# The first expert group of the last mixture written into the last two recurrent steps

**Profile.** One profiled execution on the slowest core, in us unless ns is written; L12 is line 12 of the kernel. 1 busy time (PEld: TensorE's weight loads), 2 busy tenths in 40 slices (PEclk: granted clock), 3 DMA queues, 4 the chain that ended last, 5 costly groups with the idle time before them and its releaser, 6 DMA issues.

```text
span 988.8 us, 11329 instructions
## 1 busy us (share of the span) xinstructions
PE 935.9 (95%) x3178; PEld 487.0 (49%) x3178; DVE 644.1 (65%) x1281; ACT 451.0 (46%) x745; POOL 104.7 (11%) x89
## 2 busy tenths in 40 slices
PE   7999999999999999998999988999999998789998
PEld 2566656665666656665444533333333333234443
DVE  3556566555755666554544576999999999336665
ACT  3533243442433243431001326888888887562222
POOL 0000000000000000000000010424233333220000
PEclk9999999999999999999999999999999999888999
DMA  9200000000000003002555120000000000013333
GB/s 351 95 1 1 1 1 4 1 1 1 3 0 0 0 1 88 1 1 62 135 146 149 48 59 1 0 1 0 1 0 1 0 0 1 0 38 77 87 89 99
DMA packets 17504, 38.19 MB, mean 39 GB/s; under 512 B 2416, under 2 KB 2672, under 8 KB 16944
## 3 DMA queue, kind: packets, MB, share of 16 engines
q1 hardware_dynamic: 17456, 37.61, 13.6%
HBM read 36.16 MB, written 1.44 MB: 38 GB/s over the span
## 4 chain that ended last, share of the span: by engine, by line
PE 73%; DVE 10%; issue 8%; ACT 6%; DMA 1%; POOL 1%; SPq 1%; DVEq 0%; POOLq 0%; ACTq 0%
PE bank L385 11%; PE bank L393 6%; PE bank L504 5%; PE bank L511 5%; PE bank L377 5%; PE bank L761 3%; PE bank L749 3%; PE bank L425 3%; PE bank L408 3%; PE bank L407 3%; PE bank L395 3%; PE bank L366 3%; PE bank L754 3%; PE bank L405 3%; PE bank L628 2%
## 5 line engine op out<-in xcount | busy, mean ns | idle before, releaser
L867 ACT ACTIVATE feat<-bank 128x512 f32<-128x512 f32 x128 | 75.8, 597 | 178.5 <-PE bank L385 178.3
L385 PE MATMUL bank<-stack,wfeat 128*128 128x512 f32 x256 | 127.5, 603 | 0.7 <-DVE stack L1331 0.7
L1337 DVE TENSOR_TENSOR scores<-bank,consts 128x384 f32<-128x384 f32 x128 | 71.1, 555 | 55.8 <-PE bank L395 53.3
L393 PE MATMUL bank<-feat 128*128 128x256 f32 x256 | 83.8, 409 | 4.7 <-DVE scores L1337 4.7
L1428 DVE SCALAR_TENSOR_TENSOR hh<-bank,gb 128x512 f32<-128x512 f32 x64 | 44.2, 690 | 52.8 <-PE bank L504 51.9
L858 ACT ACTIVATE stack<-bank 64x512 f32<-64x512 f32 x64 | 37.8, 591 | 88.7 <-PE bank L377 88.7
L628 PE MATMUL bank<-wk,wrwkv 128*128 128x512 f32 x128 | 66.4, 643 | 11.4 <-DVE wk L1602 9.7
L393 PEld LDWEIGHTS bank<-feat 128*128 128x128 f32 x256 | 40.4, 189 | 57.4 <-issue 36.8
L504 PE MATMUL bank<-nrm,wmoe 128*128 128x512 f32 (+1 forms) x128 | 65.4, 596 | 0.0
L511 PE MATMUL bank<-hh,wmoe 128*128 128x512 f32 x128 | 64.4, 593 | 0.0
L1343 DVE TENSOR_SCALAR den<-bank 128x4 f32<-128x4 f32 x64 | 10.4, 162 | 81.8 <-PE bank L408 81.8
(11 more groups left out here) (180 smaller groups left out, 1768.3 us busy)
## 6 DMA issues: line engine op xcount, KB each, us to landing
gb<-gates SPq DMA_DIRECT2D x96, 256.0 KB, 4.2
wrwkv<-in_wrwkv_dram SPq DMA_DIRECT2D x1, 3328.0 KB, 19.2
wgu<-in_wgu_dram SPq DMA_DIRECT2D x1, 1088.0 KB, 20.9
x<-in_x_dram SPq DMA_DIRECT2D x4, 256.0 KB, 4.4
wmoe<-in_keys_dram SPq DMA_DIRECT2D x1, 1024.0 KB, 9.8
wmoe<-in_vals_dram SPq DMA_DIRECT2D x1, 1024.0 KB, 11.7
out_dram<-x SPq DMA_DIRECT2D x4, 256.0 KB, 6.3
wdn<-in_wdn_dram SPq DMA_DIRECT2D x1, 576.0 KB, 21.8
```

What stands on the lines that cost most here:

```text
L385: pe.matmul(bank[FEAT[f % 2]][:, :], wfeat[:, h, :], stack[:, s, h, :], start=True, stop=True).then_inc(S["feat_done"], 1)
L393: pe.matmul(bank[SC][:, 0:T], fk[:, b * T:b * T + P], fq[:, b * T:(b + 1) * T], start=True, stop=True)
L867: act.activation(feat[:, p % 2, (f // 2) % 2, f % 2, :], bank[FEAT[f % 2]][:, :], ACT.Exp).then_inc(S["feat_exp"], 1)
L1337: dve.tensor_tensor(scores[:, i, :], bank[SC][:, 0:3 * P], causal, ALU.mult).then_inc(S["masked"], 1)
```

**Timings so far.**

| | us |
|---|---|
| median of 3 runs | 992.89 (991.95 to 994.45) |
| profiled execution, its own time | 990.64 |
| its span | 988.8 |
| TensorE busy | 935.9 (95%) |
| VectorE busy | 644.1 (65%) |
| ScalarE busy | 451.0 (46%) |
| GpSimd busy | 104.7 (11%) |
| mean granted TensorE clock | 0.986 |

**Computes.**

```python
# recurrent network, per layer (l), after which the mixture below reads layernorm(x)
h = layernorm(x, ln1_w[l], ln1_b[l])            # k, v, r from h and its shift
x = x + einsum(sigmoid(r) * wkv(decay, first, k, v), Wo[l])
h = layernorm(x, ln2_w[l], ln2_b[l])
kf = square(relu(xk @ Wck[l].T))
x = x + sigmoid(xr @ Wcr[l].T) * (kf @ Wcv[l].T)

# second mixture
logits = _l2norm(xf) @ _l2norm(gate_w).T
scores = sigmoid(logits)
topk_scores, topk_idx = top_k(scores, 8)
combine = one_hot(topk_idx) weighted by topk_scores / sum(topk_scores)
routed = sum_e combine_e * ((silu(xf @ w_gate_e) * (xf @ w_up_e)) @ w_down_e)
return routed + silu(xf @ sw_gate) * (xf @ sw_up) @ sw_down
```

**Change tried.** The recurrent loop now ends at `s = 15`; what remained is written out for items 14 (`A`) and 15 (`Z`) on every engine, with the first group's routing and expert chunks between the parts. The first group's logits read the normalized tokens directly, without GpSimd's copy, and so do the second's. The router weights' norms are computed two steps earlier. The last item's ffn gate goes to bank 6, and the expert products to banks 4, 1 (gate), 3, 2 (up) and, for the first group's down products, 0. The other three expert groups keep their order.

```diff
-            def logits(n, E, b):
+            def logits(n, E, b, own=None):
                 static, sq, w = (SIDE0[2], None, esel) if E == E0 else (SIDE1[2], tokens_sq, rgate)
                 cols = E0 if E == E0 else E1 + 1
                 fixed(pe)
-                pe.wait_ge(S["rng_ready"], n + 1)
+                if own:
+                    static = group(nrm, own)
+                    pe.wait_ge(S["ln_normed"], norm_moe1(own))
+                else:
+                    pe.wait_ge(S["rng_ready"], n + 1)
...
-            def center_moe1(j):
+            def center_moe1(j, b):
                 pe.wait_ge(S["x3_added"], j)
-                if j == 3:
-                    pe.wait_ge(S["x_mid"], ITEMS)
-                center_group(norm_moe1(j), group(x, j), TAIL[j - 1])
-            def variance_moe1(j):
-                variance_group(norm_moe1(j), SIDE1[0], TAIL[j - 1])
+                center_group(norm_moe1(j), group(x, j), b)
+            def variance_moe1(j, b):
+                variance_group(norm_moe1(j), SIDE1[0], b)
...
-            for s in range(2, STEPS):
+            for s in range(2, ITEMS):
...
-                if s == LAST + 6:
-                    pe.wait_ge(S["normed2"], ITEMS)
-                    logits(NG + 1, E1, CEN2)
-                finish(variance_moe1, s - 5)
...
-                if s == ITEMS:
+                if s == ITEMS - 2:
...
-                if s == ITEMS:
-                    pe.wait_ge(S["gw_guard"], 1)
-                finish(center_moe1, s - 4)
-                if s == LAST + 8:
-                    turn_gates(NG + 1, E1, CEN2)
...
+            A, Z = ITEMS - 2, ITEMS - 1
+            def gate_product(g, c):
+                fixed(pe)
+                pe.wait_ge(S["silu_done"], C1 * g + max(c - 1, 0))
+                if c == 0:
+                    pe.wait_ge(S["su_done"], C1 * g)
+                pe.matmul(bank[GATE[c % 2]][:, :], wgu[:, c * P:(c + 1) * P], group(nrm, g),
+                          start=True, stop=True).then_inc(S["g_done"], 1)
+            def up_product(g, c):
+                fixed(pe)
+                pe.wait_ge(S["su_done"], C1 * g + max(c - 1, 0))
+                pe.matmul(bank[UP[c % 2]][:, :], wgu[:, (C1 + c) * P:(C1 + c + 1) * P], group(nrm, g),
+                          start=True, stop=True).then_inc(S["u_done"], 1)
+            def up1(g, c):
+                gate_product(g, c)
+                if c < C1 - 1:
+                    up_product(g, c)
+            def down1(g, c, b):
+                if c == 0:
+                    pe.wait_ge(S["y_added"], g)
+                pe.wait_ge(S["h1_done"], C1 * g + c + 1)
+                pe.matmul(bank[b][:, :], wdn[:, c, :], hh[:, c % 3, :], start=(c == 0),
+                          stop=(c == C1 - 1)).then_inc(S["down1_done"], 1)
+            pe.wait_ge(S["normed1"], ITEMS)
+            center_moe1(1, LN_SIDE)
+            kvr(Z, 2)
+            variance_moe1(1, LN_SIDE)
+            for j in range(FC):
+                ffn_up(A, j)
+            ffn_gate(A)
+            ffn_down(A, 0)
+            ffn_down(A, 1)
+            pe.wait_ge(S["rgate_in"], 16)
+            pe.wait_ge(S["ln_logged"], norm_moe1(1))
+            logits(NG + 1, E1, LN_SIDE, 1)
+            output(Z)
+            center2(Z)
+            ffn_down(A, 2)
+            variance2(Z)
+            ffn_down(A, 3)
+            pe.wait_ge(S["ck_relu"], FC * Z)
+            center_moe1(2, SIDE)
             pe.wait_ge(S["wgu_in"], 16)
             pe.wait_ge(S["wdn_in"], 16)
...
+            pe.wait_ge(S["cr_bounded"], Z)
+            gate_product(1, 0)
+            turn_gates(NG + 1, E1, LN_SIDE)
+            pe.wait_ge(S["x_mid"], ITEMS)
+            up_product(1, 0)
+            variance_moe1(2, SIDE)
+            pe.wait_ge(S["normed2"], ITEMS)
+            gate_product(1, 1)
+            pe.wait_ge(S["logged2"], ITEMS)
+            up_product(1, 1)
+            for j in range(FC):
+                ffn_up(Z, j)
+            ffn_gate(Z)
+            pe.wait_ge(S["ck_relu"], FC * ITEMS)
+            center_moe1(3, SIDE)
+            up1(1, 2)
+            ffn_down(Z, 0)
+            ffn_down(Z, 1)
+            variance_moe1(3, SIDE)
+            pe.wait_ge(S["gt_copied"], NG + 2)
+            down1(1, 0, DOWN_FIRST)
+            up1(1, 3)
+            ffn_down(Z, 2)
+            ffn_down(Z, 3)
+            pe.wait_ge(S["ln_logged"], norm_moe1(3))
+            logits(NG + 2, E1, SIDE, 2)
+            down1(1, 1, DOWN_FIRST)
+            up1(1, 4)
+            down1(1, 2, DOWN_FIRST)
+            up1(1, 5)
+            down1(1, 3, DOWN_FIRST)
+            up1(1, 6)
+            pe.wait_ge(S["kv_gated"], ITEMS)
+            center_moe1(4, LN_LATE)
+            down1(1, 4, DOWN_FIRST)
+            turn_gates(NG + 2, E1, SIDE)
+            up1(1, 7)
+            down1(1, 5, DOWN_FIRST)
+            variance_moe1(4, LN_LATE)
+            up1(1, 8)
+            for c in range(6, C1):
+                down1(1, c, DOWN_FIRST)
...
-            def experts1(g, first, final):
...
+            def experts1(g, final):
...
-                        down1(c - 2)
-                    if first and c == 0:
-                        pe.wait_ge(S["x3_added"], NG)
-                        pe.wait_ge(S["ck_relu"], FC * ITEMS)
-                        center_group(norm_moe1(NG), group(x, NG), SIDE)
-                    if first and c == 1:
-                        variance_group(norm_moe1(NG), SIDE1[0], SIDE)
+                        down1(g, c - 2, DOWN_LATER)
                     if not final and c == 2:
                         pe.wait_ge(S["gt_copied"], NG + g + 1)
-                        pe.wait_ge(S["ln_logged"], norm_moe1(NG))
...
-            experts1(1, True, False)
+            pe.wait_ge(S["cr_bounded"], ITEMS)
             with pe.Fori(2, NG) as g:
-                experts1(g, False, False)
-            experts1(NG, False, True)
+                experts1(g, False)
+            experts1(NG, True)
...
+            A, Z = ITEMS - 2, ITEMS - 1
+            def silu(g, c):
+                act.wait_ge(S["g_done"], C1 * g + c + 1)
+                act.wait_ge(S["su_done"], C1 * g + max(c - 1, 0))
+                rows = slice(0, P) if c < C1 - 1 else slice(64, P)
+                act.activation(hr[rows, c % 2, :], bank[GATE[c % 2]][0:P - rows.start, :],
+                               ACT.Silu).then_inc(S["silu_done"], 1)
+            log_gate(A - 1)
+            log_var2(A)
+            rstd2(A)
+            sigmoid_gate(A - 1)
+            square_moe1(1, LN_SIDE)
+            exp_key(Z)
+            exp_past(Z)
+            exp_own(Z)
+            floor_r(Z)
+            log_moe1(1, LN_SIDE)
+            exp_r(Z)
+            exp_moe1(1)
+            relu(A, 0)
+            relu(A, 1)
+            square_relu(A, 0)
+            log_den(Z)
+            invert_den(Z)
+            square_tokens(NG + 1, 1)
+            relu(A, 2)
+            relu(A, 3)
+            floor_gate(A)
+            square_relu(A, 1)
+            exp_gate(A)
+            square2(Z)
+            gate_exp(NG + 1, E1)
+            log_gate(A)
+            log_var2(Z)
+            rstd2(Z)
+            sigmoid_gate(A)
+            square_moe1(2, SIDE)
+            log_moe1(2, SIDE)
+            exp_moe1(2)
+            silu(1, 0)
+            silu(1, 1)
+            relu(Z, 0)
+            relu(Z, 1)
+            square_relu(Z, 0)
+            square_tokens(NG + 2, 2)
+            relu(Z, 2)
+            relu(Z, 3)
+            floor_gate(Z)
+            square_relu(Z, 1)
+            square_moe1(3, SIDE)
+            silu(1, 2)
+            exp_gate(Z)
+            log_gate(Z)
+            sigmoid_gate(Z)
+            log_moe1(3, SIDE)
+            exp_moe1(3)
+            silu(1, 3)
+            silu(1, 4)
+            silu(1, 5)
+            gate_exp(NG + 2, E1, by_tanh=True)
+            silu(1, 6)
+            square_moe1(4, LN_LATE)
+            silu(1, 7)
+            silu(1, 8)
+            log_moe1(4, LN_LATE)
+            exp_moe1(4)
...
+            A, Z = ITEMS - 2, ITEMS - 1
+            add_ffn(A - 2)
+            pool.wait_ge(S["gw_guard"], 1)
+            pool.tensor_tensor(gn[:, 3, 0:E1], gn[:, 2, 0:E1], minus_half[:, 0:E1], ALU.pow).then_inc(S["gw_inv"], 1)
+            shift2(A)
+            state_den(Z)
+            state_num(Z)
+            add_ffn(A - 1)
+            inverse_norms(1)
+            shift2(Z)
+            add_ffn(A)
+            inverse_norms(2)
+            add_ffn(Z)
+            pool.sem_inc(S["rng_ready"], 2)
+            with pool.Fori(2, NG) as g:
                 routing_input(NG + g + 1, norm_moe1(g + 1), SIDE1[2], g + 1)
                 inverse_norms(g + 1)
...
+            A, Z = ITEMS - 2, ITEMS - 1
+            def gated(g, c):
+                n = C1 * g + c
+                dve.wait_ge(S["silu_done"], n + 1)
+                if c < C1 - 1:
+                    dve.wait_ge(S["u_done"], (C1 - 1) * g + c + 1)
```

(188 more changed lines are left out.)

4 lines of the change are left out of this document (removed).

**Forecast.** TensorE was taken to bound the kernel at both ends of the stretch and starve between, 833 to 910 us. 23.2 - 4.5 - 3 - 2 = 13.7 us gained; predicted 979.5 us, range 973 to 986.

**After the run.** Change in run time: -1.3%.

The changed kernel takes 980.08 us (median of 4 runs, 979.05 to 981.78) against 992.91 us before (4 runs): 12.8 us less, ratio 0.9873 with a 95% interval of 0.9855 to 0.989. The profiled execution took 980.45 us with a span of 978.6 us.

A forecast was written before the change was run, and what follows sets the result against it.

The forecast's parts named there:

- Starts some 20 us sooner, spread near 866 us: First expert group's route in the drain: could start some 20 us sooner, its spread gates landing near 866 us.
- The products moved into the drain lie on the path: First group's products, moved into the drain, lie on the path to the end, since groups two to four follow without gap.
- 23.2 us of idle and slow time: TensorE from 833 to 910 us: 53.8 us of full-speed work in 77 us, so 23.2 us idle or slow.
- The clock was counted as a loss: TensorE, 833 to 910 us: granted clocks of 0.91, 0.79 and 0.86, counted with idle time in the 23.2 us.
- ten instead of four, perhaps 3 us reach TensorE: ScalarE's table loads of 1.28 us: about ten for four, 7.7 us more, perhaps 3 us reaching TensorE as two silus wait.
- 4.5 us before 851 stay: The 18 us before 851 us lose 4.5 us to idle time and clock; the last item's same chain stays there.
- VectorE's wait on the spread and the clock, 2 us: VectorE's in-order waits on the spread of the gates, and the clock, take perhaps 2 us of the gain.

**Why the prediction came out near, and where its reasons failed.**

Forecast were 979.5 us, range 973 to 986; measured were 980.08 us against 992.91 us before. The size is right. One of the reasons is wrong.

**The main cause is the earlier routing of the first expert group.** In the changed kernel its logits start at 850.5 us instead of 870.5, while the last recurrent item still gives TensorE work; its spread gates are there when its down products can start. A kernel with this routing early, but with all of the group's products behind the last item as before, took 981.43 us. The same kernel with the routing late as well took 991.66 us, by the medians the time of the kernel before (992.11 us in those runs). There TensorE waited 5.9 us for the gates and 1.6 us for the first weighted chunk. In the kernel before, the late logits also held up the third group's sum, which stood behind them in VectorE's order: it could have been formed from 855.6 us on and started at 875.43, and TensorE waited 2.9 us for it.

**What the rest of the new order gives stays open.** The normalizations were early in both of those runs, so by the medians they alone gain nothing that shows. The traces are less plain. From the last item's third projection to the end they show 152.9 us in the kernel before, 145.9 with the normalizations early and the routing late, 137.8 with the routing early too, and 138.3 in the changed kernel: 8.1 us for the route, 7.0 us for the rest of the order. The traced execution with the late routing was one of four near 987.3 us; six others took 991.6 to 995.2 us at a lower mean clock. Against 981.43 us the route is worth 6 us by the faster cluster and 10 us by the median.

**"Starts some 20 us sooner, spread near 866 us": held.** The logits came 20.0 us earlier, the first weighted chunk at 867.4 us instead of 889.9. (The two figures did not fit each other: 20 us ahead of 889.9 is 870; the chunk came 22.5 us sooner.)

**"The products moved into the drain lie on the path": this step failed.** I took 23.2 us of idle and slow time as room that moved products would fill. Putting them back behind the last item, with their silus, cost 1.35 us (981.43 against 980.08 us), within the intervals of both (ratios to before 0.9858 to 0.9914 and 0.9855 to 0.989). The room was in the main not a lack of products. TensorE stood still largely because the route, with its small logits, its choice on VectorE and its DMA, came last in a fixed order; once it runs beside the last item, the same products run closed up in either order (6.7 us idle between 833 and 910 us with the products behind, 7.9 us with them in the drain).

**The clock was counted as a loss that work would fill, without saying how it comes back.** It is the larger part of the gain in the traces: from 833 to 910 us the slow clock cost 9.7 us before and 1.6 us after, idle time 13.5 and 7.9 us. That idle gaps bring it is shown: ten products of constants put into the waits of the kernel before, with nothing else moved, raised the granted clock of 851 to 882 us from 0.79 to 1.00 and took 6.9 us off (985.17 against 992.11 us). So a wait can be paid twice, as idle time and as half speed behind it. Not each is: behind the same wait of 1.88 us, ahead of the ffn of the last item but one, the same eight pieces took 3.95 us in the changed kernel's trace and 5.63 us in that of the variant with the products behind. What decides between the two is open. A pair of pieces shows as 1.02 us at the one level (2.4 GHz) and as 1.9 to 2.07 us at the other (1.2 GHz). The Trainium skill, "TensorE: Matmul & The Clock Gate", section "What's actually happening", says that the slow clock is the default and that activity releases it; by that rule, filling a wait with any product should help, and these runs agree.

**Table loads, "ten instead of four, perhaps 3 us reach TensorE": the count held, the cost fits.** Ten stand between 863 and 906 us, each 1.28 us. With relu in place of the first three silus six of them went and the stretch from item 15's third projection to the end was 134.6 instead of 138.3 us in the traces, 3.7 us less (only the one with relu has a half-clock stretch early on, worth 1.5 us, so this is rough); the medians, 978.42 and 980.08 us, are not told apart. This also suggests why moving the products gained nothing that shows: in these traces they save about 3 us (134.6 against 137.8 us with the products behind), and the loads between the silus take it. The Trainium skill, "ScalarE: Activation LUTs", section "What ACT_TABLE_LOAD costs", puts one load at about 1283 ns, as here, and a whole switch at 2.66 us with a drain. Here the silu ahead of a load ends at 873.22 us, the load starts at 873.24 and the exp behind it at 874.53, so there is no such drain on either side; the measurement decides.

**"4.5 us before 851 stay": partly.** In the changed kernel's trace that stretch has 2.3 us of idle time at clock 1.00; in two of its variants the clock there was 0.91, as before. The code up to there is the same in the three, so that term differs from execution to execution. **"VectorE's wait on the spread and the clock, 2 us":** the wait is 1.0 us and the clock 1.6 us.

The sum came out (13.7 us forecast, 12.8 measured) in part by luck. In the traces idle and slow time fall from 23.2 to 9.5 us, as forecast, but of the 9.5 only 2.3 lie before 851 us (4.5 forecast) and 7.2 behind it (5 forecast), and what took the rest away was the route's place and the clock rather than the products said to fill it.

**What to carry to other kernels.**

Where an engine idles in a drain, ask which short serial chain comes last there (here logits, choice, gates, a DMA spread) and start that chain earlier; moving large products into the gap may add nothing, and interleaving functions of different tables on ScalarE can cost what it gains. Look behind each wait of TensorE for a slow stretch, and count it with the wait where there is one. A few products of constants in the waits are a cheap way to measure what the clock costs.

**What the runs showed that I had not expected.**

Work without use made a tuned kernel faster: ten extra products, 6.9 us less. And after a silu, ScalarE loads a table for the log and another for the exp behind it (five loads within 9.2 us, 873.24 to 882.43 us), while in the recurrent loop, ahead of which the kernel preloads one table by name (`natural_log_exp_and_others`), none shows between them.

Open is what the interleaved products are worth by the medians: the three variants (978.42, 980.08 and 981.43 us) have 4 runs each, and the 3 us of products and of loads rest on one trace of each. Open too is a kernel with the early normalizations whose route stands exactly where it stood before: in the one with the late routing TensorE has one product between the logits and the turning of the gates, the kernel before three.
